# Six buffers, three product banks and a second store queue in the source-table stage of a graph network

## The chip, the cores and the metric

The kernel runs on one core of one Trainium2 chip. The metric is the device time of the whole program in microseconds (us); a lower time is better. Matmuls run on TensorE (PE), elementwise work on VectorE (DVE) and ScalarE (ACT), gathers are issued by GpSimd (POOL), and before the change all plain transfers are issued by SyncE (SP) on one queue.

## What is computed

There are 50000 nodes with 128 features and 50000 edges, sorted by destination. One attention layer is followed by three message-passing layers, with a residual and a layer norm behind each part:

```python
h_src, h_dst = x @ W_src, x @ W_dst                       # L0: attention over edges, 8 heads
s = einsum(leaky_relu(h_src[src] + h_dst[dst], 0.2), attn)
alpha = segment_softmax(s, dst)
out = segment_sum(h_src[src] * alpha, dst) @ W_out + b_out + x
x = layernorm(x + layernorm(out) * gamma + beta)
y = x
for l in range(3):                                        # L1: mean over incoming edges
    m = relu(concat([y[dst], y[src]]) @ psi_w[l] + psi_b[l])
    agg = segment_sum(m, dst) / max(deg, 1)
    y = relu(concat([y, agg]) @ phi_w[l] + phi_b[l]) + y
return layernorm(x + y @ dp_w + dp_b)
```

## The kernel before

The program has three parts that follow each other on every engine, separated by a semaphore (`phase_done`).

**The source-table stage.** It computes `hs_table = x @ W_src` (50000 x 128, in DRAM) in 100 tiles of 500 nodes (`TILES`, `TN`). For each tile SP loads 128 rows of 2000 bytes, columns of the transposed input, into `xt_in` (L453). TensorE multiplies four blocks of 125 nodes into one PSUM bank (L470). ScalarE copies the bank to `hs_out` (L481), and SP stores it as 500 rows of 512 bytes, laid out as 125 partitions by four rows (L457). `xt_in` and `hs_out` have three buffers each and the product two banks. SP's program goes, for each tile i: wait until the product of tile i-3 is made, issue load i, wait until tile i-3 is copied, issue store i-3 (`table_sync`). ScalarE's copy i waits for product i and for the landing of store i-3, whose buffer it takes. At the same time VectorE prepares index tables (`prep_vector`); its results are turned by TensorE behind the table (`columns_tensor`), and SP writes them out (`tables_sync`).

**The attention stage.** It runs over 125 batches of 400 nodes as a software pipeline, and each engine's order is written out by hand; the edge scores are handled in groups of four batches. SP (`attend_sync`) issues the loads of batch i, at every fourth batch the load of a group's masks (L932), which waits until VectorE has made `seg_sum` (L1141), and behind it the stores of older batches: `x1` (L938), rows of `y` (L941) and rows of the residual (L943). ScalarE begins each body with the copy of the `y` product of batch d = i-13 into `fy_b` (L1044); it waits for the landing of `y` store d-4, which used the same buffer. VectorE makes the residual rows of batch d in `fres_b` (L1118); it waits for the landing of residual store d-4. TensorE's products L986 of batch i share a bank with the `y` product and wait for the copy L1044 of batch i-13. Its next products, L995 of batch i-1, wait for L1118 of batch i-13, the one that VectorE handles in the same body.

**The three layers.** Batches of 400 nodes again, with gathers of `y` rows by GpSimd (L1385). The change does not touch them.

A helper `walk` writes out the loop: `i.slot(n)` is the buffer that batch or tile i has of n, `i.back(n)` the one n earlier, `i.use(n)` how often that buffer was used before.

Of the kernel before, what the change touches and what calls it, by code (L numbers as in the profile page):

```python
# [31 lines left out]
D = 128  # L32
# [5 lines left out]
BATCHES = N // BN  # L38
# [11 lines left out]
TP, TT = 125, 4  # L50
TN = TP * TT
TILES = N // TN
LAYERS = 3
EPS = 1e-5
BIG = 1e30
# [42 lines left out]
def walk(eng, body, count, lag, reach=2, pause=None, meanwhile=None, unroll=UNROLL):  # L98

    first = -(-(lag + reach) // unroll)
    for off in range(first * unroll):
        body(At(0, off, count, unroll))
    turns = count // unroll
    for start, end in ((first, turns),) if pause is None else ((first, pause), (pause, turns)):
        if start == pause:
            meanwhile()
        with eng.Fori(start, end) as turn:
            for off in range(unroll):  # L110
                body(At(turn, off, count, unroll))
    for off in range(count % unroll + lag):
        body(At(0, turns * unroll + off, count, unroll))

def wait(eng, sem, value):

    if not isinstance(value, int) or value > 0:
        eng.wait_ge(sem, value)

def gnn_kernel(nc, xT, x, dst_heads, dst_raw, edge_cuts, src_flat, dst_pad, w_src, w_dst, attn, w_out, b_out, gamma, beta, norm_cols,
               psi_dst, psi_src, psi_b, phi_x, phi_agg, phi_b, dp_w, dp_b, out):
    ctx = ExitStack()
    with ctx:
        scope = [ctx]

        def sb(name, shape, dt=FP32):
            return scope[-1].enter_context(nc.sbuf_tensor(name, shape, dt))
# [7 lines left out]
        def sem(name):  # L137
            return ctx.enter_context(nc.semaphore(name))
# [5 lines left out]
        hs_table = dram("hs_table", [N, D])  # L144
        attT = dram("attT", [D, N])
        resid_rows = dram("resid_rows", [N, D])
        xT_l = [dram(f"xT_{l}", [D, N]) for l in range(LAYERS)]
        y_table = [dram(f"y_table_{l}", [N, D]) for l in range(LAYERS)]
# [12 lines left out]
        w_src_s = sb("w_src_s", [D, D])  # L161
# [29 lines left out]
        bank = [ctx.enter_context(nc.psum_tensor(f"bank{i}", [128, 512], FP32)) for i in range(8)]  # L191
# [244 lines left out]
            nc.tensor.matmul(bank[4][:, 0:3], centre[:], norm_c[:], start=True, stop=True).then_inc(col_done, 1)  # L436

        xt_in = sb("xt_in", [D, 3, TN])
        hs_out = sb("hs_out", [TP, 3, TT, D])  # L440
        t_in = [sem(f"t_in{s}") for s in range(3)]
        t_out = [sem(f"t_out{s}") for s in range(3)]
        t_mm = sem("t_mm")
        t_ev = sem("t_ev")

        def rows_of(table, i):
            return table[bass.ds(i.n(0, TN), TN), :].rearrange("(t p) d -> p t d", p=TP)

        def table_sync(sp):
            def body(i):  # L450
                if i.live():
                    wait(sp, t_mm, i.n(-2))
                    sp.dma_start(xt_in[:, i.slot(3), :], xT[:, bass.ds(i.n(0, TN), TN)]).then_inc(t_in[i.slot(3)], 16)  # L453
                k = i.back(3)
                if k.live():
                    sp.wait_ge(t_ev, k.n(1))
                    sp.dma_start(rows_of(hs_table, k), hs_out[:, k.slot(3), :, :]).then_inc(t_out[k.slot(3)], 16)  # L457
            walk(sp, body, TILES, 3)
            for s in range(3):
                sp.wait_ge(t_out[s], 16 * len(range(s, TILES, 3)))  # L460

        def table_tensor(pe):
            pe.wait_ge(const_in, ALL_CONSTS)

            def body(i):
                if i.live():
                    pe.wait_ge(t_in[i.slot(3)], i.use(3, 1) * 16)
                    wait(pe, t_ev, i.n(-1))
                    for t in range(TT):
                        last = nc.tensor.matmul(bank[i.slot(2)][0:TP, t * D:(t + 1) * D],  # L470
                                                xt_in[:, i.slot(3), t * TP:(t + 1) * TP], w_src_s[:], start=True, stop=True)
                    last.then_inc(t_mm, 1)

            walk(pe, body, TILES, 0, pause=3, meanwhile=lambda: prep_tensor(pe))

        def table_scalar(act):
            def body(i):
                if i.live():
                    act.wait_ge(t_mm, i.n(1))
                    wait(act, t_out[i.slot(3)], i.use(3) * 16)  # L480
                    nc.scalar.copy(hs_out[:, i.slot(3), :, :].rearrange("p t d -> p (t d)"),  # L481
                                   bank[i.slot(2)][0:TP, :]).then_inc(t_ev, 1)
            walk(act, body, TILES, 0)

        give_back()

# [61 lines left out]
        def twin(name):  # L548
            handle = next(paired)
            name_of[handle.num] = name  # L550
            return handle
# [3 lines left out]
        e_loaded, e_gathered, e_indexed, e_link, e_scored, e_terms_in, e_turned, e_ran, e_shifted, e_probs, e_result, e_scattered, e_kept = [  # L555
            twin(s) for s in ("e_loaded", "e_gathered", "e_indexed", "e_link", "e_scored", "e_terms_in", "e_turned", "e_ran",
                             "e_shifted", "e_probs", "e_result", "e_scattered", "e_kept")]
        zero_made = sem("zero_made")
        zero_out = sem("zero_out")

        hd_table = dram("hd_table", [N, D])
        max_table = dram("max_table", [N, H])
# [329 lines left out]
        fres_b = sb("fres_b", [CP, 4, CT, D])  # L892
        fy_b = sb("fy_b", [CP, 4, CT, D])
# [7 lines left out]
        h_dl_in = [sem(f"h_dl_in{s}") for s in range(4)]  # L901
        h_mask_in = [sem(f"h_mask_in{s}") for s in range(2)]
        h_x1_out = [sem(f"h_x1_out{s}") for s in range(4)]
        h_res_out = [sem(f"h_res_out{s}") for s in range(4)]
        h_y_out = [sem(f"h_y_out{s}") for s in range(4)]
        (h_idx, h_hd, h_hdev, h_near, h_slot, h_u, h_pre, h_leaky, h_prod, h_score, h_msg, h_node, h_agg, h_att, h_c1, h_sq1, h_v1,
         h_ln1, h_r1, h_n1, h_s2, h_c2, h_sq2, h_v2, h_ln2, h_r2, h_x1, h_turned, h_res, h_y, h_yev) = [sem("h_" + s) for s in (
             "idx", "hd", "hdev", "near", "slot", "u", "pre", "leaky", "prod", "score", "msg", "node", "agg", "att", "c1", "sq1", "v1",
# [4 lines left out]
        def node_rows(table, i):  # L913
            return table[bass.ds(i.n(0, BN), BN), :].rearrange("(c p) d -> p c d", p=CP)

        def attend_sync(sp):
            def body(i):
                if i.live():
                    wait(sp, h_hd, i.n(-7))
                    apart(sp)  # L920
                    wait(sp, h_s2, i.n(1 - AHEAD))
                    apart(sp)
                    sp.dma_start(fx_b[:, i.slot(AHEAD), :], xT[:, bass.ds(i.n(0, BN), BN)]).then_inc(h_x_in[i.slot(8)], 16)
                    wait(sp, h_slot, i.n(-3))
                    sp.dma_start(fdl_b[:, i.slot(4), :].unsqueeze(1),
                                 dloc_d[bass.ds(i.n(0, K), K), :].rearrange("k s -> (k s)").partition_broadcast(WIN)
                                 ).then_inc(h_dl_in[i.slot(4)], 16)
                if i.opens(Q):
                    s = i.slot(2 * Q) // Q
                    held = min(Q, BATCHES - i.n()) * K if i.fixed else Q * K  # L930
                    wait(sp, q_seg_sum, i.use(Q, -1))
                    sp.dma_start(fmask_b[0:held * H, s, :, :].rearrange("p m s -> p (m s)"),  # L932
                                 masks_d[bass.ds(i.n(0, K), held), :, :].rearrange("k m s -> k (m s)").unsqueeze(1)
                                 .broadcast_to([held, H, 4 * SLOTS])).then_inc(h_mask_in[s], 16)
                b, d = i.back(15), i.back(17)
                if b.live():
                    sp.wait_ge(h_x1, b.n(1))
                    sp.dma_start(xT_l[0][:, bass.ds(b.n(0, BN), BN)], x1T_b[:, b.slot(4), :]).then_inc(h_x1_out[b.slot(4)], 16)  # L938
                if d.live():
                    sp.wait_ge(h_yev, d.n(1))  # L940
                    sp.dma_start(node_rows(y_table[0], d), fy_b[:, d.slot(4), :, :]).then_inc(h_y_out[d.slot(4)], 16)  # L941
                    sp.wait_ge(h_res, d.n(1))
                    sp.dma_start(node_rows(resid_rows, d), fres_b[:, d.slot(4), :, :]).then_inc(h_res_out[d.slot(4)], 16)  # L943
            walk(sp, body, BATCHES, 17, reach=4, unroll=AHEAD)
            for s in range(4):
                for o in (h_x1_out, h_y_out, h_res_out):
                    sp.wait_ge(o[s], 16 * len(range(s, BATCHES, 4)))

        def attend_gpsimd(pool):
            def body(i):  # L950
# [86 lines left out]
        def attend_scalar(act):  # L1037
            def body(i):
                m, a, b, d = i.back(9), i.back(10), i.back(11), i.back(13)
                shifts, summed = i.back(6), i.back(8)  # L1040
                if d.live():
                    act.wait_ge(h_y, d.n(1))
                    wait(act, h_y_out[d.slot(4)], d.use(4) * 16)
                    nc.scalar.copy(fy_b[:, d.slot(4), :, :].rearrange("p c d -> p (c d)"), out_p[0:CP, :]).then_inc(h_yev, 1)  # L1044
                if summed.opens(Q):
                    act.wait_ge(q_turned, summed.use(Q, 1))
# [48 lines left out]
        def attend_vector(dve):  # L1095
# [3 lines left out]
            def body(i):  # L1099
                j, p, m, a, b, d = i.back(1), i.back(2), i.back(9), i.back(10), i.back(11), i.back(13)  # L1100
# [13 lines left out]
                                    ALU.is_equal).then_inc(h_node, 1)  # L1114
                if d.live():
                    dve.wait_ge(h_turned, d.n(1))
                    wait(dve, h_res_out[d.slot(4)], d.use(4) * 16)
                    v.tensor_tensor(fres_b[:, d.slot(4), :, :], row_p[0:CP, :].rearrange("p (c d) -> p c d", d=D),  # L1118
                                    dpb_bc[0:CP, :].unsqueeze(1).broadcast_to([CP, CT, D]), ALU.add).then_inc(h_res, 1)
                if maxes.opens(Q):  # L1120
                    s = maxes.slot(2 * Q) // Q
# [625 lines left out]
```

## Time and profile before

| | us |
|---|---|
| time, median of 3 runs | 3385.04 (3375.54 to 3391.53) |
| profiled execution: its time | 3367.01 |
| profiled execution: its span | 3365.2 |
| granted TensorE clock, mean over the span | 0.937 |
| source-table stage, first load to last landing | 13.5 to 323.9 |
| attention stage | about 338 to 1380 |

The profile is of one execution, whose time is 18 us below the median of the timed runs. Times in the rows below are us from the start of the span, and "PE", "DVE" and so on are the engines. "SPq" is SyncE's DMA-issuing instructions; their length is the time that the issue holds SP's program, not that of the transfer. A bracket at the end of a row is the idle time of the engine just before it and what ended it.

### The profile page before, as it was taken

The page shows a single profiled execution, that of the slowest core. Times are in us where ns is not written, and L with a number is a line of the kernel's source. Part 1 is how long each engine was busy: PE and PEld are TensorE (multiplying, and loading weights), DVE is VectorE, ACT ScalarE, POOL GpSimd, SP SyncE. Part 2 cuts the span into 40 slices and gives each one's busy share as a digit, 9 for nine tenths or more (in the row PEclk, how much of TensorE's full clock was granted, in tenths as well). Part 3 has the DMA queues.
Part 4 walks back from the last instruction along what each step waited for, and adds up shares of the span by engine and source line. Part 5 has one row for each costly group of instructions (what it writes and reads, how often), then busy time and mean ns, then how long its engine had stood idle before and what let it go on. Part 6 is the DMA issues. An engine that isn't in the chain of part 4 may idle for free.

```text
span 3365.2 us, 74835 instructions
## 1 busy us (share of the span) xinstructions
PE 3062.3 (91%) x20161; PEld 2577.8 (77%) x20161; DVE 2405.2 (71%) x6311; ACT 1795.0 (53%) x3665; POOL 2014.8 (60%) x2013
## 2 busy tenths in 40 slices
PE   5665799999999999799999998999999899999998
PEld 4554577777777777688888887888888788888886
DVE  7000698888888888566666665666666589999998
ACT  1111477777777777344444443444444356666666
POOL 0000776555555540477777776777777677777775
PEclk6555799999999999899999999999999999999999
DMA  5554566655656554588878776777887778887776
GB/s 162 172 171 151 158 181 180 192 164 174 189 153 194 170 168 131 164 224 225 225 222 225 222 217 189 224 222 224 226 222 225 195 202 225 222 216 216 217 214 174
DMA packets 643913, 660.03 MB, mean 196 GB/s; under 512 B 65318, under 2 KB 543335, under 8 KB 643645
## 3 DMA queue, kind: packets, MB, share of 16 engines
q1 hardware_dynamic: 579034, 526.45, 52.1%
q0 software_dynamic: 64736, 132.11, 17.5%
q8 instruction: 37, 0.61, 0.1%
q14 instruction: 106, 0.87, 0.1%
HBM read 426.61 MB, written 231.68 MB: 196 GB/s over the span
## 4 chain that ended last, share of the span: by engine, by line
POOL 42%; PE 19%; issue 18%; SPq 9%; DMA 6%; DVE 4%; ACT 1%; POOLq 1%; DVEq 0%; ACTq 0%
POOL rows_b L1385 41%; SPq L453 6%; PE bank L995 3%; DMA resid_rows<-fres_b 3%; PE bank L1001 2%; PE bank L1005 2%; PE bank L1011 2%; PE bank L986 2%; PE bank L1026 2%; PE bank L975 2%; PE bank L980 2%; PE bank L976 2%; SPq L457 1%; PE bank L1022 1%; POOL frows_b L957 1%
## 5 line engine op out<-in xcount | busy, mean ns | idle before, releaser
L1385 POOL DMA_INDIRECT rows_b<-y_table,idx_b x1500 | 1468.0, 979 | 618.9 <-issue 448.1
L957 POOL DMA_INDIRECT frows_b<-hs_table,fidx_b x500 | 539.4, 1079 | 669.8 <-DVE fidx_b L1097 293.9
L1591 DVE TENSOR_TENSOR pre_b<-bank,rows_b 128x512 f32<-128x512 f32 x375 | 257.7, 687 | 331.2 <-issue 237.4
L1488 PE MATMUL bank<-z_b,to_slot 128*128 128x128 f32 x3000 | 411.9, 281 | 57.5 <-DVE pre_b L1591 56.5
L1480 PE MATMUL bank<-psi_dst_s,xt_b 128*128 128x128 f32 x3000 | 404.7, 279 | 32.7 <-DMA xt_b<-xT 15.3
L1488 PEld LDWEIGHTS bank<-z_b,to_slot 128*128 128x128 f32 x3000 | 367.2, 193 | 75.8 <-issue 65.1
L1585 DVE TENSOR_SCALAR to_node<-iota_row,dloc_c,invdeg_c 128x128 f32<-128x128 f32 x1500 | 422.6, 366 | 0.0
L1541 ACT COPY agg_b<-bank 128x400 f32<-128x400 f32 x375 | 181.8, 485 | 420.6 <-PE bank L1496 420.6
L1496 PE MATMUL bank<-to_node,m_b 128*128 128x128 f32 x3000 | 397.7, 276 | 3.4 <-ACT m_b L1549 3.4
L1480 PEld LDWEIGHTS bank<-psi_dst_s,xt_b 128*128 128x128 f32 x3000 | 371.9, 195 | 35.0 <-issue 29.2
L1549 ACT ACTIVATE m_b<-pre_b 128x512 f32<-128x512 f32 x375 | 235.2, 627 | 299.4 <-DVE pre_b L1591 297.8
L1545 ACT ACTIVATE relu_b<-bank,phi_b_col 128x400 f32<-128x400 f32 x375 | 222.5, 593 | 280.3 <-PE bank L1504 280.3
L1496 PEld LDWEIGHTS bank<-to_node,m_b 128*128 128x128 f32 x3000 | 366.0, 193 | 4.1 <-ACT m_b L1549 4.1
L1503 PE MATMUL bank<-xt_b,phi_x_s 128*128 128x400 f32 x750 | 314.7, 501 | 0.0
L1504 PE MATMUL bank<-agg_b,phi_agg_s 128*128 128x400 f32 x750 | 313.2, 499 | 0.0
L1512 PEld LDWEIGHTS bank<-psi_src_s,xnew_b 128*100 128x100 f32 x2000 | 247.2, 167 | 79.2 <-issue 41.8
L470 PE MATMUL bank<-w_src_s,xt_in 128*125 128x128 f32 x800 | 203.2, 434 | 113.2 <-DMA xt_in<-in_xT 56.8
L1610 DVE TENSOR_TENSOR xnew_b<-relu_b,xt_b 128x400 f32<-128x400 f32 x375 | 215.8, 575 | 117.1 <-ACT relu_b L1545 116.7
L470 PEld LDWEIGHTS bank<-w_src_s,xt_in 128*125 128x125 f32 x800 | 174.7, 322 | 141.6 <-ACT hs_out L481 93.7
L1574 DVE TENSOR_TENSOR z_b<-bank,psi_b_bc 128x512 f32<-128x512 f32 x375 | 255.4, 681 | 9.8 <-PE bank L1480 5.3
L1512 PE MATMUL bank<-psi_src_s,xnew_b 128*100 128x128 f32 x2000 | 259.5, 273 | 0.8 <-DVE xnew_b L1610 0.8
L1504 PEld LDWEIGHTS bank<-agg_b,phi_agg_s 128*128 128x128 f32 x750 | 142.9, 191 | 108.9 <-issue 0.2
(158 smaller groups left out, 5213.6 us busy)
## 6 DMA issues: line engine op xcount, KB each, us to landing
dl_b<-dloc_d SPq DMA_DIRECT2D x375, 256.0 KB
xt_b<-xT SPq DMA_DIRECT2D x375, 200.0 KB
xT<-xnew_b SPq DMA_DIRECT2D x250, 200.0 KB
y_table<-yrow_b SPq DMA_DIRECT2D x250, 200.0 KB
fdl_b<-dloc_d SPq DMA_DIRECT2D x125, 256.0 KB, 5.2
xt_in<-in_xT SPq DMA_DIRECT2D x100, 250.0 KB, 6.3
hs_table<-hs_out SPq DMA_DIRECT2D x100, 250.0 KB
fx_b<-in_xT SPq DMA_DIRECT2D x125, 200.0 KB, 5.8
```

The costliest lines, as they stand in the source:

```text
L470: last = nc.tensor.matmul(bank[i.slot(2)][0:TP, t * D:(t + 1) * D], xt_in[:, i.slot(3), t * TP:(t + 1) * TP], w_src_s[:], start=True, stop ...
L957: nc.gpsimd.indirect_dma_start(frows_b[:, i.slot(AHEAD), k, :], None, hs_table, bass.IndirectOffsetOnAxis(ap=fidx_b[:, i.slot(AHEAD), k:k ...
L1385: nc.gpsimd.indirect_dma_start(rows_b[:, i.slot(UNROLL), k, :], None, table, bass.IndirectOffsetOnAxis(ap=idx_b[:, i.slot(UNROLL), k:k + 1 ...
L1480: last = nc.tensor.matmul(wide[0][:, b * D:(b + 1) * D], xt_b[:, i.slot(UNROLL), FROM[b]:FROM[b] + WIN], psi_dst_s[:, l, :], start=True, s ...
L1488: last = nc.tensor.matmul(wide[1][:, b * D:(b + 1) * D], to_slot[:, j.slot(2), b * SLOTS:(b + 1) * SLOTS], z_b[:, j.slot(2), b * D:(b + 1) ...
L1496: last = nc.tensor.matmul(bank[0][:, FROM[b]:FROM[b] + WIN], m_b[:, k.slot(2), b * D:(b + 1) * D], to_node[:, k.slot(2), b, :], start=b == ...
L1503: nc.tensor.matmul(bank[1][:, 0:BN], phi_x_s[:, l, :], xt_b[:, q.slot(UNROLL), :], start=True, stop=False)
L1504: nc.tensor.matmul(bank[1][:, 0:BN], phi_agg_s[:, l, :], agg_b[:, q.slot(2), :], start=False, stop=True).then_inc(g_q, 1)
L1512: last = nc.tensor.matmul(bank[2 + y.slot(2)][0:CP, c * D:(c + 1) * D], xnew_b[:, y.slot(UNROLL), c * CP:(c + 1) * CP], last_w, start=True ...
L1574: v.tensor_tensor(z_b[:, i.slot(2), :].rearrange("p (k d) -> p k d", k=K), wide[0][:, 0:BS].rearrange("p (k d) -> p k d", k=K), psi_b_bc[: ...
L1585: last = v.tensor_scalar(to_node[:, j.slot(2), b, :], iota_row[:], dloc_c[:, bass.ds(j.n(0, K) + b, 1)], invdeg_c[:, bass.ds(j.n(0, K) + b ...
L1591: v.tensor_tensor(pre_b[:, j.slot(2), :], wide[1][:, 0:K * D], rows_b[:, j.slot(UNROLL), :, :].rearrange("p k d -> p (k d)"), ALU.add).the ...
```

## The change

In the table stage, `xt_in`, `hs_out` and their semaphores get six buffers (`TB`), and the product a third bank (banks 0, 1 and 5). SP issues loads alone; load i waits only for the product of tile i-6. The stores move to ScalarE's program and its own queue: the body of tile i waits for product i and for the landing of store i-6, copies tile i, and then issues store i-1.

Two semaphores of a path that is not run here now share others. In the attention stage the four semaphores of the `y` stores and the four of the residual stores become four, `h_rows_out`, one for each buffer. Both stores of a batch count on it, and both the copy L1044 and the addition L1118 of batch d now wait until both stores of batch d-4 have landed.

```diff
+TB = 6
...
-        xt_in = sb("xt_in", [D, 3, TN])
-        hs_out = sb("hs_out", [TP, 3, TT, D])
+        xt_in = sb("xt_in", [D, TB, TN])
+        hs_out = sb("hs_out", [TP, TB, TT, D])
...
+        table_p = (bank[0], bank[1], bank[5])
...
         def table_sync(sp):
             def body(i):
                 if i.live():
-                    wait(sp, t_mm, i.n(-2))
-                    sp.dma_start(xt_in[:, i.slot(3), :], ...)
-                k = i.back(3)
-                if k.live():
-                    sp.wait_ge(t_ev, k.n(1))
-                    sp.dma_start(rows_of(hs_table, k), hs_out[:, k.slot(3), :, :]).then_inc(t_out[k.slot(3)], 16)
+                    wait(sp, t_mm, i.n(1 - TB))
+                    sp.dma_start(xt_in[:, i.slot(TB), :], ...)
...
         def table_tensor(pe):
...
-                    wait(pe, t_ev, i.n(-1))
+                    wait(pe, t_ev, i.n(-2))
...
         def table_scalar(act):
...
-                    wait(act, t_out[i.slot(3)], i.use(3) * 16)
+                    wait(act, t_out[i.slot(TB)], i.use(TB) * 16)
...
+                k = i.back(1)
+                if k.live():
+                    act.wait_ge(t_ev, k.n(1))
+                    act.dma_start(rows_of(hs_table, k), hs_out[:, k.slot(TB), :, :]).then_inc(t_out[k.slot(TB)], 16)
...
         def attend_sync(sp):
...
-                    sp.dma_start(node_rows(y_table[0], d), fy_b[:, d.slot(4), :, :]).then_inc(h_y_out[d.slot(4)], 16)
+                    sp.dma_start(node_rows(y_table[0], d), fy_b[:, d.slot(4), :, :]).then_inc(h_rows_out[d.slot(4)], 16)
                     sp.wait_ge(h_res, d.n(1))
-                    sp.dma_start(node_rows(resid_rows, d), fres_b[:, d.slot(4), :, :]).then_inc(h_res_out[d.slot(4)], 16)
+                    sp.dma_start(node_rows(resid_rows, d), fres_b[:, d.slot(4), :, :]).then_inc(h_rows_out[d.slot(4)], 16)
...
         def attend_scalar(act):
...
-                    wait(act, h_y_out[d.slot(4)], d.use(4) * 16)
+                    wait(act, h_rows_out[d.slot(4)], d.use(4) * 32)
...
         def attend_vector(dve):
...
-                    wait(dve, h_res_out[d.slot(4)], d.use(4) * 16)
+                    wait(dve, h_rows_out[d.slot(4)], d.use(4) * 32)
```

## Rows read from the trace of the kernel before

**Rows 1.** Windows: length, PE, PEld, DVE, ACT, POOL busy, PEclk, DMA share, GB/s.
```profile
28.00:150.00 122.00, 82.15 (x322) 70.24 (x322) 42.70 (x72) 23.99 (x41) 4.85 (x4) 0.51 0.59 174
150.00:300.00 150.00, 103.56 (x401) 88.88 (x402) 0.00 (x0) 29.25 (x50) 0.00 (x0) 0.50 0.58 171
```

**Rows 2.** Timeline, 148.9 to 156 us: start, length, engine, line.
```profile
148.86 0.30 SPq L457 DMA_DIRECT2D hs_table<-hs_out  x1
149.41 2.31 SPq L453 DMA_DIRECT2D xt_in<-in_xT  x1
149.87 2.07 PE L470 MATMUL bank<-w_src_s,xt_in 128*125 128x128 f32 x8 [0.99 <-ACT hs_out L481]
151.94 0.30 SPq L457 DMA_DIRECT2D hs_table<-hs_out  x1
152.20 0.58 ACT L481 COPY hs_out<-bank 125x512 f32<-125x512 f32 x1 [2.41 <-DMA hs_table<-hs_out]
152.62 1.96 SPq L453 DMA_DIRECT2D xt_in<-in_xT  x1
...
154.78 0.30 SPq L457 DMA_DIRECT2D hs_table<-hs_out  x1
155.14 0.58 ACT L481 COPY hs_out<-bank 125x512 f32<-125x512 f32 x1 [2.36 <-DMA hs_table<-hs_out]
```

**Rows 3.** Waits of 0 to 650 us: total, times, longest; last, SP's own.
```profile
ACT hs_out L481 <- DMA hs_table<-hs_out: 236.3, 97, 3.7
SPq L453 <- PE bank L470: 8.1, 3, 6.5
```

**Rows 4.** Windows with loads alone (18 to 19), the start, and stores alone.
```profile
18.00:19.00 1.00, 0.00 (x0) 0.00 (x0) 1.00 (x1) 0.00 (x0) 0.00 (x0) 1.00 0.97 366
22.00:28.00 6.00, 3.00 (x22) 2.62 (x20) 5.86 (x5) 1.17 (x2) 0.00 (x0) 1.00 0.50 134
314.00:322.00 8.00, 6.24 (x22) 4.35 (x22) 3.50 (x12) 1.12 (x2) 0.00 (x0) 0.50 0.36 109
```

**Rows 5.** Chain of waits at the stage's end: start, length, what.
```profile
310.38 6.48 DMA hs_table<-hs_out
...
317.55 6.39 DMA hs_table<-hs_out
```

**Rows 6.** Waits of the attention stage, 340 to 1400 us.
```profile
ACT fy_b L1044 <- DMA y_table<-fy_b: 68.8, 27, 3.4
DVE fres_b L1118 <- DMA resid_rows<-fres_b: 35.5, 23, 2.1
PE bank L995 <- DVE fres_b L1118: 18.0, 21, 2.2
```

**Rows 7.** Timeline, 462 to 470 us, around the stores of one group.
```profile
462.86 0.36 SPq L941 DMA_DIRECT2D y_table<-fy_b  x1
463.26 0.67 SPq L943 DMA_DIRECT2D resid_rows<-fres_b  x1
466.64 0.59 ACT L1044 COPY fy_b<-bank 100x512 f32<-100x512 f32 x1 [1.82 <-DMA y_table<-fy_b]
467.37 1.13 PE L986 MATMUL bank<-w_dst_s,fx_b 128*128 128x128 f32 x8
468.21 0.69 DVE L1118 TENSOR_TENSOR fres_b<-bank,dpb_bc 100x512 f32<-100x512 f32 x1 [1.04 <-DMA resid_rows<-fres_b]
469.05 1.13 PE L995 MATMUL bank<-fhd_b,fslot_b 128*128 128x128 f32 x8 [0.54 <-DVE fres_b L1118]
```

**Rows 8.** Chain of waits, 455 to 500 us.
```profile
463.26 4.85 DMA resid_rows<-fres_b
...
475.74 0.89 PE bank L986 x8
476.63 0.98 PE bank L995 x8
...
494.14 4.83 DMA resid_rows<-fres_b
```

## What the change was predicted to do

> **What bounds the kernel now.** I read the stages apart, by windows, because shares over the span mix them. In the table stage no engine is busy all the time: from 150 to 300 us TensorE works 103.56 of 150 us, ScalarE 29.25, and the DMA engines show a share of 0.58 at 171 GB/s [rows 1]. A tile moves a load and a store of 256,000 bytes each (128 x 2000 and 500 x 512), so 512,000 bytes at 171 GB/s make 2.99 us for a tile; the copies at 152.20 and 155.14 stand 2.94 us apart [rows 2]. What sets these 2.99 us? Three readings give nearly the same number, and the prediction hangs on telling them apart.
>
> The first: SP's issues. A load's issue holds SP for 2.31 us and a store's for 0.30 us; with the gaps between, SP is full [rows 2]. The second: three buffers. Copy i waits 97 times, 236.3 us in all, for a store to land [rows 3]. The ring is a copy of 0.58 us, some 2.0 us until SP comes to its store (152.78 to 154.78) [rows 2] and a landing that takes 6.4 us [rows 5]: 9.0 us for three tiles, 3.0 us for one. The third: the DMA engines that carry the stores. Between 314 and 322 us only stores are in flight. They move 109 GB/s and the share is 0.36, so between five and six of 16 engines are at work; loads alone reach 366 GB/s at 0.97, all 16 [rows 4]. A store therefore takes 256,000 / 109,000 = 2.35 us of its few engines, and a load 256,000 / 366,000 = 0.70 us of every engine, those few included: 3.05 us for a tile on the engines that do both, against 2.99 measured. The mean share of 0.58 hides this: it averages few full engines with many that carry loads alone.
>
> I take the third, for one reason: in the drain, where neither a load's issue nor its transfer is in the way and several stores stand in the queue, stores still go at 2.35 us each [rows 4]. SP's 2.31 us is then no cost of issuing but the time until the queue takes more. The ring of buffers closes at 3.0 us because landings are stretched by the same engines.
>
> In the attention stage, the chain of waits goes round once in four batches: residual store, VectorE, then TensorE without a break, then VectorE's group work and SP's mask load, and the next residual store, 494.14 - 463.26 = 30.9 us later [rows 8]. Whatever is put into this ring is paid in every group.
>
> **The change part by part.** *Six buffers and the third bank.* They take away the wait of ScalarE for landings and that of TensorE for the copy (0.99 us before a product [rows 2]). Both waits end no earlier than the engines deliver stores, so in the steady part I cost their removal at nothing: what is late next is the same store. Bounds: if the five or six engines set 2.99 us, 0; if the loads came to lie beside the stores, 2.99 - 2.35 = 0.64 us a tile; over the some 95 tiles between 28 and 310 us that is 61 us. TensorE's 2.07 us a tile [rows 2] lies under 2.35 and can't bind before it.
>
> *Start and end of the stage.* SP waits 8.1 us for TensorE in its first loads [rows 3]; with six buffers loads 4 to 6 go out before the first product, some 2 x 0.70 = 1.4 us of transfer taken out of the busy part. Between 22 and 28 us only 134 GB/s moved instead of 171 [rows 4]: 6 x 37 / 171 = 1.3 us to win. Against this, the first store goes out behind copy 1, not behind copy 0, a copy and a product later. I take -2 us, between -4 and +2. The end is full already: 109 GB/s up to 322 us [rows 4].
>
> *Stores in ScalarE's program.* Per tile a copy of 0.58 and an issue of 0.30 us, under 1 us of 2.99 with its gaps: hidden by the stores themselves. The wait ahead of the issue is for the copy just before; behind it in the program stands the next copy, and behind that the next product. If the issue is held as SP's load is now, 2.31 us, the sum is 0.58 + 0.30 + 2.31 + 0.2 of gaps = 3.4 us and the cover is gone: 0.4 us x 95 = 39 us. I take 0: a store takes 6.4 us to land [rows 5] but only 2.35 of the engines, so more than one is queued, and work remains while ScalarE copies. On SP, nothing but loads is left, which wait for products made long before.
>
> The Trainium skill, "DMA: Bandwidth & Descriptors", section "Issuing engines are not separate DMA queues", holds that transfers begun on several engines run on the same DMA engines and save only the time that the sequencer takes to initiate them. It speaks against a gain from the second queue: by it the stage keeps 2.99 us a tile, while by the first reading above, in which the 2.31 us are SP's own, it would fall towards 2.35 us. No row here shows two hardware queues at once.
>
> *The shared semaphores.* This edit looks like housekeeping, and it has a price. ScalarE's copy L1044 and VectorE's L1118 now wait for both stores of batch d-4. For VectorE nothing changes: the residual store is issued 0.40 us behind the `y` store and lands later. ScalarE, which today starts at 466.64 when the `y` store has landed, would start with VectorE at about 468.21, when the residual store has [rows 7]: 1.57 us later. TensorE's L986 follows that copy by 0.73 us (466.64 to 467.37), and L995 follows L986 by 0.89 us (475.74 to 476.63 in a stretch without waits) [rows 7, 8]. So L995 can start at 468.21 + 0.73 + 0.89 = 469.83 in place of 469.05: +0.78 us. Today L986 is done while L1118 is awaited; afterwards it stands behind the same landing. ScalarE's later work in that body moves by 1.57 us too, but its squares are needed only behind L995, and it has idle time before the next copy; I cost that at nothing. How often: ScalarE waits for a `y` store 27 times, and L995 waits for L1118 21 times [rows 6]. I count the 21 groups in which the residual landing is what TensorE waits for: 21 x 0.78 = 16 us. Bounds: 0, if the delay vanishes in some other wait of the ring; 21 x 1.57 = 33 us, if all of the later start is paid. I take 17 us, the 16 and a little for the six other groups, since TensorE runs without a break from L995 to the end of the group [rows 8].
>
> The sum is -2 + 0 + 17 = +15 us: 3367 becomes 3382 us in a profiled execution. That execution lay 18 us under the median of the timed runs, 3385; on the median's footing the change gives 3400 us.
>
> **The rivals.**
>
> *The added wait is absorbed.* The table keeps its pace and ScalarE's later copy costs TensorE nothing: 3385 - 2 = 3383 us. For it: ScalarE waits in only 27 of 125 batches [rows 6]. Against it: TensorE idles 0.54 us before L995 in such a group and is then the chain for most of 31 us [rows 7, 8].
>
> *The stage was bound by SP or by the buffers.* With two queues, loads lie beside stores and a tile takes 2.35 us: -61 us, with +17 of the attention stage 3341 us, faster. For it: 236.3 us of ScalarE's waits for landings [rows 3] and an SP that is always issuing. Against it: 3.05 us of work on the store's engines explain 2.99 us with no room left.
>
> *ScalarE is held by its own issues.* If its queue takes a next store only when the one before is through, copy and issue add up to the 3.4 us worked out above: +39 us, with +15 some 3439 us. It decides as soon as fewer than two stores are queued while ScalarE copies. The slow landing [rows 5] speaks against it.
>
> **How the numbers follow.** My forecast gets 0.60, the absorbed wait 0.17, the faster table 0.11, the held ScalarE 0.12. What this kernel's measurement can tell from no change is about 0.5%, 17 us. The forecast of +15 us has its own range of 3385 to 3415 us, and some four tenths of it lie beyond +17: 0.24 slower and 0.36 same. With the absorbed wait same is 0.53; slower is 0.24 + 0.12 = 0.36; faster is 0.11. Towards both outer cases, and with the runs' own spread of 16 us, the range goes from 3355 to 3425 us.
>
> **What would show it.** In the changed profile the steady table should still show 171 GB/s and 2.99 us a tile, with its waits moved: loads' and stores' issues held on their two queues, and the last landing within a few us of 323.9. Stores alone should still go at 109 GB/s. In the attention stage ScalarE's L1044 should wait for the residual stores rather than for those of `y`, TensorE should idle before L986 instead of L995, and a group should take some 31.7 us instead of 30.9. I am wrong if the steady rate rises above 180 GB/s, if ScalarE's issues leave the store's engines idle between stores, or if the groups still take 30.9 us.

## The result, and the profile after

The changed kernel takes 3414.22 us (median of six runs, 3405.10 to 3419.81) against 3388.24 us for the kernel before on the same footing: a ratio of 1.0082, 95% interval 1.006 to 1.0104. The change costs 28 us by the ratio and 26 by the medians; +15 us were forecast. Its profiled execution took 3412.39 us with a span of 3410.6.

Where the lost time lies can be read from stage borders in the two profiles. The attention stage's first load is issued at 338.2 us before and 338.4 after: the table stage has kept its length. Its last store lands at 323.9 us before and 323.6 after. The last copy of `y` rows (L1044, now L1046) starts at 1375.2 and 1406.5: the attention stage is 31 us longer. The rest of the profiles' difference, some 14 us, lies in the three layers, which the change does not touch; from their first `agg_b` copy to their last they take 1946 us before and 1962 after, and between 1951 and 1961 us in the other profiled kernels below, so I take that for spread between executions.

A window of the steady table after the change (length, busy time of PE, PEld, DVE, ACT, POOL, then PEclk, DMA share, GB/s):

```profile
150.00:300.00 150.00, 103.28 (x400) 88.63 (x400) 0.00 (x0) 29.54 (x51) 0.00 (x0) 0.50 0.56 170
```

170 GB/s stand against 171 [rows 1]: 3.01 us a tile against 2.99, with twice the buffers and two queues. The timeline shows what became of the waits. First ScalarE's own row of events:

```profile
149.72 0.58 ACT L480 COPY hs_out<-bank 125x512 f32<-125x512 f32 x1 [2.27 <-PE bank L469]
149.88 2.74 ACTq L485 DMA_DIRECT2D hs_table<-hs_out  x1
152.77 0.58 ACT L480 COPY hs_out<-bank 125x512 f32<-125x512 f32 x1 [2.47 <-PE bank L469]
152.93 2.57 ACTq L485 DMA_DIRECT2D hs_table<-hs_out  x1
```

ScalarE now holds the role that SP had [rows 2]: its issue of a store is held 2.57 to 2.74 us. The lines' own views say it for all 100 issues (durations least, median, most, in ns). The load's issue on SP took 2286 ns in the median in the kernel before (L453, the first row) and is no longer held after the change (L456); the store's issue on ScalarE is L485.

```profile
L453 SPq DMA_DIRECT2D xt_in<-in_xT x100: 328/2286/3122, 13.5 to 307.9; - x100
L485 ACTq DMA_DIRECT2D hs_table<-hs_out x100: 276/2572/5084, 23.1 to 315.9; - x100
```
```profile
L456 SPq DMA_DIRECT2D xt_in<-in_xT x100: 328/333/790, 13.4 to 293.4; - x100
```

SP waits for TensorE's products instead, before nearly every load (total, times, longest):

```profile
SPq L456 <- PE bank L469: 221.8, 93, 5.6
```

In the attention stage the waits have moved as the shared semaphores make them (total, times, longest), to be read beside [rows 6]:

```profile
ACT fy_b L1046 <- DMA resid_rows<-fres_b: 102.3, 27, 5.1
PE bank L988 <- ACT fy_b L1046: 52.1, 27, 3.2
DVE fres_b L1120 <- DMA resid_rows<-fres_b: 33.4, 23, 2.8
PE bank L997 <- DVE fres_b L1120: 7.4, 5, 2.6
```

The same 27 waits of ScalarE last 102.3 us instead of 68.8, and now for the residual's store. TensorE waits for ScalarE's copy before L988 (L986 before the change) rather than for VectorE before L997 (L995). One group's timeline, the one that answers to [rows 7]:

```profile
468.07 0.58 ACT L1046 COPY fy_b<-bank 100x512 f32<-100x512 f32 x1 [3.38 <-DMA resid_rows<-fres_b]
468.09 0.69 DVE L1120 TENSOR_TENSOR fres_b<-bank,dpb_bc 100x512 f32<-100x512 f32 x1 [1.01 <-DMA resid_rows<-fres_b]
468.80 1.13 PE L988 MATMUL bank<-w_dst_s,fx_b 128*128 128x128 f32 x8 [1.53 <-ACT fy_b L1046]
469.77 1.06 PE L997 MATMUL bank<-fhd_b,fslot_b 128*128 128x128 f32 x8
```

The copy and the addition start together, released by the same landing. L997 starts 1.68 us after L1120 (468.09 to 469.77), where L995 started 0.84 us after L1118 [rows 7]: 0.84 us later in this group. Over the groups of the stage 1.68 and 0.84 are the medians too.

In 21 groups that would be 18 us of the 31. The prediction had no term for what the next rows show. Another group of the changed kernel, 200 us on:

```profile
663.61 2.05 PE L988 MATMUL bank<-w_dst_s,fx_b 128*128 128x128 f32 x8 [2.56 <-ACT fy_b L1046]
665.45 1.68 PE L997 MATMUL bank<-fhd_b,fslot_b 128*128 128x128 f32 x8
```
```profile
663.60:667.10 3.50, 3.49 (x17) 3.50 (x18) 2.19 (x4) 2.92 (x6) 0.00 (x0) 0.55 0.95 269
667.10:690.00 22.90, 22.90 (x143) 18.18 (x142) 20.26 (x39) 18.25 (x34) 12.33 (x12) 1.00 0.42 130
```

After 2.56 us of idle the granted clock is at its lower level, 1.2 GHz, for 3.4 us: from L988 to L997 it takes 1.84 us here and 0.97 in the group at 468 us. Then it is back at 2.4 GHz (1.00). Cutting the stage into its groups of four batches, by the starts of L1120, 12 of 27 groups hold at least 1.7 us at the lower level after the change and 3 before. Groups with one have a median length of 33.83 us, groups without 31.97; before, those without took 31.52. All 27 together: 893.8 us after, 864.4 before, 29.4 us more.

The same batches can be set side by side in the two profiles. The 13 groups without such a stretch in either kernel are 0.65 us longer after the change, on average. The 11 groups that have it only after the change are 2.32 us longer, 25.5 us in all, and the 3 that had it before are 4.5 us shorter in all. With 0.65 us in each of the 27 groups the wait costs 17.5 us, and some 12 us are left for the clock. That split is an estimate: the groups with a fall may also be those with the longer waits. TensorE's idle before L988 was 1.72 to 2.67 us in the 12 groups and 0 to 3.24 us in the other 15.

### The profile page after: what moved, and what is told of

The parts are those of the page before. It is cut to its first block, busy times and chain, and to the rows that moved or that the text cites. A ratio compares the mean times of both kernels' runs of the same rounds, so it can differ in the third digit from the quotient of the medians.

```text
span 3410.6 us, 74817 instructions
## 1 busy us (share of the span) xinstructions
PE 3071.2 (90%) x20161; PEld 2583.8 (76%) x20161; DVE 2414.4 (71%) x6311; ACT 1792.6 (53%) x3665; POOL 2031.5 (60%) x2013
## 4 chain that ended last, share of the span: by engine, by line
POOL 42%; PE 20%; issue 18%; ACTq 8%; DMA 5%; DVE 3%; ACT 2%; SPq 1%; POOLq 1%; DVEq 0%
POOL rows_b L1387 41%; ACTq L485 7%; DMA resid_rows<-fres_b 4%; PE bank L997 3%; PE bank L988 3%; PE bank L1003 2%; PE bank L1007 2%; PE bank L1013 2%; PE bank L1028 2%; PE bank L977 2%; PE bank L978 1%; PE bank L982 1%; PE bank L1024 1%; POOL frows_b L959 1%; DVE norm_b L1173 1%
## 5 line engine op out<-in xcount | busy, mean ns | idle before, releaser
L988 PEld LDWEIGHTS bank<-w_dst_s,fx_b 128*128 128x128 f32 x1000 | 136.3, 202 | 123.7 <-issue 56.6
```

## The experiments

Ratios are to runs of the kernel before on the same chip, with 95% intervals.

**The table's part alone.** As the changed kernel, but `y` stores count on semaphores that the table stage has finished with, and residual stores on their own:

```diff
-        h_rows_out = [sem(f"h_rows_out{s}") for s in range(4)]
+        h_res_out = [sem(f"h_res_out{s}") for s in range(4)]
+        h_y_out = t_out[0:4]
+        y_base = [16 * len(range(s, TILES, TB)) for s in range(4)]
```

> The table part of the change alone: six buffers, three banks, ScalarE's own store queue; the attention stage keeps separate semaphores for the two kinds of store. Theory (the few DMA engines that carry the stores set 2.99 us a tile; the shared semaphores cost the time): within 0.3% of before, steady table at 170 to 172 GB/s, attention stage 338 to some 1375 us. Rival (ScalarE is held by its own issues, or the second queue disturbs later stages): the whole +26 us of the change, 1.008, is here.

Measured 0.9982, 0.9965 to 0.9999. The steady table moves 170 GB/s, and the last `y` copy starts at 1377.8 us. By the ratio the table's edit gains 6 us, with an interval from 0.3 to 12; the stage borders in the profile show no gain. The loss isn't here.

**The shared semaphores alone.** The kernel before with the attention stage's edits:

```diff
-                    wait(act, h_y_out[d.slot(4)], d.use(4) * 16)
+                    wait(act, h_rows_out[d.slot(4)], d.use(4) * 32)
...
-                    wait(dve, h_res_out[d.slot(4)], d.use(4) * 16)
+                    wait(dve, h_rows_out[d.slot(4)], d.use(4) * 32)
```

> The shared semaphores alone, table stage as before. Theory: 1.008 of before, +28 us: some 16 us because L995 starts 0.78 us later in 21 groups, the rest because the longer idle before L986 halves the granted clock for 3.4 us or more in many groups. Rival (the loss comes from the table's edit): 1.000.

Measured 1.0102, 1.007 to 1.0134. The whole loss is in an edit that moves no data.

```profile
ACT fy_b L1043 <- DMA resid_rows<-fres_b: 107.3, 27, 4.9
PE bank L985 <- ACT fy_b L1043: 57.1, 27, 3.0
```

The same 27 waits again. In 16 of 27 groups the clock falls; their median is 34.30 us against 32.18 in the others.

**TensorE kept at work through the wait.**

```diff
+                    if i.opens(Q) and (not i.fixed or i.n() >= AHEAD):
+                        wait(pe, h_ln1, a.n())
+                        for _ in range(FILL):
+                            nc.tensor.matmul(var1_p[:, 400:512], centre[:], ident[:, 0:112], start=True, stop=True)
                     wait(pe, h_yev, i.n(-12))
```

> The changed kernel with eight additional matmuls of 112 columns (1.7 us) in TensorE's program at every fourth batch, just ahead of the wait for ScalarE's copy; their product is not used. Theory: the wait stays, but TensorE works through it, the granted clock stays at its upper level, and the 10 to 15 us that the clock costs come back: 3398 to 3404, 1.003 to 1.005 of before, with at most 25 us of the attention stage at half clock instead of 48. Rival (the clock costs nothing on the chain): 1.008 or more, since the additional work can only add.

Measured 1.0068, 1.0046 to 1.009: a miss. The clock did come back (5 groups of 27 with a fall, PEclk 0.98 in the stage against 0.96), but the groups without one took 32.41 us, and all 27 together 894.0, no less than in the changed kernel. Where a turn of the 16-batch loop begins, TensorE is late by itself (at 564 us it stood idle for 2.34 us, for which the profile shows no wait), and the additional products stood in the chain: L993 (L986 before) began 4.4 to 5.7 us after the copy in these five groups instead of 0.64. A second kernel leaves those groups out:

```diff
-                    if i.opens(Q) and (not i.fixed or i.n() >= AHEAD):
+                    if i.opens(Q) and i.off % AHEAD and (not i.fixed or i.n() >= AHEAD):
```

> As the filled kernel, but without the additional matmuls in the groups where TensorE itself is late because a turn of its loop begins; there they stood on the chain (4.7 to 5.0 us between copy and L986's products instead of 0.64). Theory: the clock's part comes back without that cost, 3396 to 3402, 1.004 to 1.006 of before. Rival (the lower clock lies beside other waits): 1.007 or more, as the changed kernel.

Measured 1.0052, 1.0031 to 1.0072, within what was expected. All 27 groups together take 880.7 us in its profile, 13 fewer than in the changed kernel, although TensorE does more work and ScalarE waits just as long (106.1 us, 28 times). In the five groups at a turn of the loop these products still began 1.9 to 3.7 us after the copy; no run explains that. The interval still overlaps that of the changed kernel, so by time alone the clock's part is not proved; the groups set side by side point the same way. I put it at 10 to 14 us.

**The mask load two batches later.** In the changed kernel and, as a control, in the kernel before:

```diff
-                if i.opens(Q):
-                    s = i.slot(2 * Q) // Q
+                g = i.back(2)
+                if g.opens(Q):
+                    s = g.slot(2 * Q) // Q
...
-                    wait(sp, q_seg_sum, i.use(Q, -1))
+                    wait(sp, q_seg_sum, g.use(Q, -1))
```

> The changed kernel, with the mask load issued two batches later in SP's program, so that the stores no longer stand behind its wait for VectorE. Theory: the shared semaphores cost only because the stores of every fourth batch are issued late; with the stores early, ScalarE waits for neither, the +26 us vanish and the idle that the kernel before had in these groups too (some 1 us in 27 groups) goes with them: 0.988 to 0.995 of before. Rival (the shared count itself costs, in each batch): 1.005 to 1.008.

> The kernel before with the mask load two batches later in SP's program, nothing else: separate semaphores, table as before. Theory: the late stores of every fourth batch cost this kernel too; it gains what the changed kernel gained beyond the change's own loss, 0.988 to 0.992 of before, and so lies within 0.3% of the changed kernel with late masks (0.9885): shared semaphores cost nothing once the stores are early. Rival (the gain seen with late masks belongs to the shared semaphores): 0.998 to 1.002.

Measured 0.9885 (0.9864 to 0.9906) for the changed kernel with late masks and 0.9881 (0.9846 to 0.9916) for the kernel before with late masks. Both as expected, and equal within their intervals: once stores no longer stand behind SP's wait for VectorE, the shared semaphores cost nothing that can be measured. SP's wait for `seg_sum` falls from 476.6 us to 196.2 in the changed kernel, 30 times each. ScalarE's copy waits for no store any more, and TensorE's waits at the two places become few:

```profile
PE bank L998 <- DVE fres_b L1121: 10.4, 5, 3.4
PE bank L989 <- ACT fy_b L1047: 5.3, 4, 2.4
```

A group without a fall of the clock takes 29.91 us there in the median, against 31.52 before: the idle that the kernel before had in these groups is gone as well.

**The store on more engines.** The table's part alone, with each store issued as two, 112 partitions and 13:

```diff
-                    act.dma_start(rows_of(hs_table, k), hs_out[:, k.slot(TB), :, :]).then_inc(t_out[k.slot(TB)], 16)
+                    for p, q in ((0, 112), (112, TP)):
+                        act.dma_start(rows_of(hs_table, k)[p:q, :, :], hs_out[p:q, k.slot(TB), :, :]).then_inc(t_out[k.slot(TB)], 16)
```

> The table part of the change, separate semaphores in the attention stage, and each store issued as two: 112 partitions and 13. Theory (a store of 125 partitions runs on few DMA engines and these set the pace): with 112 partitions the store spreads over all engines, a tile needs 0.70 + some 0.75 us of them, and TensorE at half clock sets 2.1 to 2.3 us a tile: stage 65 to 85 us shorter, 3295 to 3315, 0.975 to 0.981 of before; ScalarE's issues fall from 2.57 to some 0.3 us. Rival (a store's issue costs its sequencer 2.5 us whatever the engines do): two issues for a tile make it slower, 5 us a tile, 1.05 or more.

Measured 0.9525, 0.9501 to 0.955: twice the gain that was expected. The rows of a window in the steady table, and of the issue:

```profile
40.00:140.00 100.00, 80.29 (x562) 67.69 (x561) 31.52 (x44) 41.04 (x70) 4.21 (x4) 0.98 1.10 363
```
```profile
L486 ACTq DMA_DIRECT2D hs_table<-hs_out x200: 323/360/1854, 23.3 to 163.7; - x100
```

The same split in the kernel before (three buffers, two banks, all issues on SP):

> The kernel before with the store issued as two (112 and 13 partitions), nothing else: three buffers, two banks, all issues on SP. Theory: the engines were the limit, so most of the gain is here too: 2.2 to 2.5 us a tile, 0.977 to 0.985 of before. Rival (three buffers and one queue are the limit): 2.9 to 3.3 us a tile, 0.998 to 1.01, since an issue is added for each tile.

Measured 0.9642, 0.9608 to 0.9675, better than expected for the same reason (the clock stood at 0.91):

```profile
40.00:140.00 100.00, 67.35 (x429) 57.68 (x430) 31.55 (x45) 31.07 (x53) 4.25 (x4) 0.91 1.00 277
```

512,000 bytes at 277 GB/s are 1.85 us a tile. So the larger part of the gain needs none of the change. With the store spread, the change's table part is worth the difference from 0.9642 to 0.9525, some 40 us: it had been made one bottleneck too early. Which piece of it (buffers, third bank or second queue) gives the 40 us was not tested. SP hardly waits in this kernel (from 30 to 200 us):

```profile
SPq L453 <- PE bank L471: 4.1, 11, 0.7
SPq L458 <- ACT hs_out L482: 1.3, 6, 0.4
```

So its three issues for each tile, with the gaps between, fill the 1.85 us, which points at the one queue rather than at the buffers; but the DMA share reads 1.00 as well.

**The version that beats both.** The table's part, the split store, separate semaphores and late masks:

> The version that the runs point to: table part of the change with the store issued as two, separate semaphores, and the mask load two batches later in SP's program. Theory: both gains add, 0.975 to 0.981 times 0.987: 0.962 to 0.969 of before, 3250 to 3275. Rival (with the stores early the semaphores' separation still saves something): below 0.962.

Measured 0.9418, 0.939 to 0.9446: 3180.61 us. That is below the range expected and where the rival put it, but not for the rival's reason: the range was built on a table gain of 0.975 to 0.981, and the table gave 0.9525. The two measured gains multiply, 0.9525 times 0.9885 being 0.9415, so nothing is left for the separate semaphores.

## Why the prediction was right, and where it was short

*The table keeps its pace.* Right, and for the reason given. Drained stores alone had shown 2.35 us each and a share of 0.36 [rows 4]. Adding a load's 0.70 us gave 3.05 us for the measured 2.99, where SP's issues and the ring of three buffers explained it too. The split store decides between the three: it adds an issue, and takes the hold away. Six buffers and a second queue had not moved the rate. The stage's last landing, 0.3 us earlier in the profile, and 0.9982 by time for this part alone are both compatible with -2 us.

The Trainium skill, "DMA: Bandwidth & Descriptors", section "Why a DMA increments its semaphore by 16 and not by 1", says that a transfer uses the largest number of engines, up to 16, that divides the slowest dimension (other than 1) on both sides; by that rule, 5 for 125 partitions, 16 for 112, 13 for 13. The trace agrees: a share of 0.36 with the 125-partition stores alone [rows 4], which is 5.8 of 16, or 5.2 beside the 1.10 that the share reads after the split, at 363 GB/s.

What the Trainium skill says in the section "Issuing engines are not separate DMA queues" of the same page, weighed in the prediction, holds here as well: 171 GB/s on one queue, 170 on two. The Trainium skill calls the issue's time there usually small beside the transfer; in this kernel the issue looked long, 2.3 to 2.7 us, and took 0.36 us once the store was spread.

*Stores in ScalarE's program cost nothing.* The sum was right, its reason only in part. ScalarE's issues are held, 2.57 us in the median, which the prediction had treated as the unlikely case with a price of 39 us. That price added the copy to the held issue. The rows show them side by side: the copy begins at 149.72 and the issue, of the store before, at 149.88. The sequencer is full, as SP's was, at the pace of the same engines. The other reason given, that SP's loads wait for products made long before, was wrong: SP waits 93 times for a product, 221.8 us in all. That costs nothing, since TensorE waits for a load only once, at the start.

*The shared semaphores cost 17 us.* The mechanism was right, place and sign: 27 waits now for the residual store, idle moved from L995 to L986, +0.84 us a group where 0.78 had been worked out. Set side by side, the groups give 17.5 us for the wait itself, close to the 17 forecast. What the sum lacked is a term for TensorE's clock. The prediction counted the new idle before L986 as a delay and nothing else; the clock falls in 12 groups instead of 3, between 0.3 us before and 2.4 us after the start of L988, at some 12 us in all by the groups and 13 by the filled kernel. With it the attention stage grew by 31 us in the profile.

That 3414 us lie within the stated range is in part luck. The upper bound of 33 us for the shared semaphores stood for a later start of ScalarE, and the upper end of 3425 for the outer rivals; neither was there for the clock. The forecast's own 3385 to 3415 us hold the result by less than 1 us.

*The rivals.* The absorbed wait is out (1.0102 for this edit alone), and so is the faster table. ScalarE was held by its issues, but not at the price of 39 us. How the loss divides between the wait, the clock and other delay in the ring stays open by some us.

## What to carry to other kernels

When several explanations give the same number for a stage, look for the moment in which one resource works alone: the drain at a stage's end showed the store's engines without loads beside them. A mean DMA share well under 1 does not say that engines are free: here it read 0.58 while stores of 125 partitions kept a few engines busy, and the same bytes stored as 112 and 13 partitions went through at twice the rate. And a semaphore shared by two transfers makes every waiter wait for the later one: before merging, ask which of the two comes late, and why, since here the wait of a mask load, ahead of both in SP's program, was the cause.

## What had not been expected of the hardware

The held issue: it moves with the store from SP (2.29 us in the median, on the load behind it) to ScalarE (2.57 us, on the next store), and is gone once the store is spread (0.36 us). So a long issue can be a sign of engines that are full, and not a cost of issuing.

The clock behind a short idle: 2.56 us of idle before a group's products were followed by 3.4 us at 1.2 GHz, while 1.53 us at 468 us were not; L988 to L997 took 1.84 us in the one and 0.97 in the other. The length of the idle alone does not decide it: a group with 1.72 us saw the clock fall, and one with 3.24 us, at 631 us, did not.
